# Moving four small ScalarE copies forward within each pair of a count-and-sum stage

**Profile.** The page is one execution under the profiler, slowest core; times in us unless marked ns, Lnnn a source line. Parts: engine busy times, 40 slices in busy tenths (PEclk is TensorE's granted clock), DMA queues, the critical chain, the costliest instruction groups (busy, mean ns, idle before and its releaser), DMA issues. The chain is left out here.

```text
span 2150.1 us, 42386 instructions
## 1 busy us (share of the span) xinstructions
PE 1895.8 (88%) x17277; PEld 1663.3 (77%) x17277; DVE 1196.0 (56%) x2265; ACT 907.5 (42%) x1880; POOL 1315.1 (61%) x1115
## 2 busy tenths in 40 slices
PE   0149999999899899897999999996989999999997
PEld 0138888888788788676898988885668999999964
DVE  6789899998899799363234344445531011111158
ACT  6559898998799789462000000001310000000043
POOL 3258888788878884111777777771127777777610
PEclk9999999999999999997999999997989999999998
DMA  4334444544554354104887878770068787878502
GB/s 121 94 131 193 189 190 185 205 187 167 197 195 186 146 196 194 61 0 190 326 316 276 313 270 305 283 268 6 0 238 316 291 310 293 307 287 306 203 14 47
DMA packets 73836, 430.20 MB, mean 200 GB/s; under 512 B 33879, under 2 KB 38000, under 8 KB 58928
## 3 DMA queue, kind: packets, MB, share of 16 engines
q1 hardware_dynamic: 35600, 377.48, 44.8%
q0 software_dynamic: 35024, 40.44, 7.3%
q10 hardware_dynamic: 3024, 9.64, 1.1%
HBM read 289.40 MB, written 138.07 MB: 199 GB/s over the span
## 5 line engine op out<-in xcount | busy, mean ns | idle before, releaser
L903 POOL DMA_INDIRECT rows<-table_dram,row_idx x1032 | 1246.6, 1208 | 468.6 <-issue 304.6
L1309 PE MATMUL ps_sum<-region,HL 128*128 128x256 fp8e4 x7644 | 888.0, 275 | 10.6 <-DMA region<-counts_dram 5.5
L1309 PEld LDWEIGHTS ps_sum<-region,HL 128*128 128x128 f16 x7644 | 747.3, 99 | 98.2 <-DMA region<-counts_dram 5.8
L1158 ACT ACTIVATE region<-ps_cnt 128x392 uint16<-128x392 f32 x1248 | 600.1, 514 | 89.9 <-PE ps_cnt L1196 78.5
L1175 PE MATMUL ps_out<-region,HL 128*128 128x256 fp8e4 x3822 | 631.8, 274 | 1.6 <-ACT sums_t L1112 1.6
L1196 PE MATMUL ps_cnt<-hot_k,hot_l 128*128 128x196 bf16 x2496 | 564.6, 252 | 49.7 <-DVE hot_k L1056 49.7
L1175 PEld LDWEIGHTS ps_out<-region,HL 128*128 128x128 f16 x3822 | 357.5, 98 | 31.2 <-issue 2.3
L1334 ACT ACTIVATE sums_t<-ps_sum 128x256 f32<-128x256 f32 x78 | 29.9, 383 | 767.9 <-PE ps_sum L1309 723.6
L1196 PEld LDWEIGHTS ps_cnt<-hot_k,hot_l 128*128 128x128 bf16 x2496 | 249.6, 100 | 78.5 <-ACT region L1158 47.5
L1056 DVE TENSOR_TENSOR hot_k<-hot_b,weight 128x1600 bf16<-128x1600 bf16 x312 | 294.7, 986 | 1.4 <-PE ps_cnt L1196 1.4
L911 DVE TENSOR_TENSOR hot_g<-rel,iota_k 128x512 f16<-128x512 f16 x258 | 108.9, 424 | 329.3 <-PE ps_g L941 327.9
(11 more groups left out here) (191 smaller groups left out, 1322.4 us busy)
## 6 DMA issues: line engine op xcount, KB each, us to landing
region<-counts_dram SPq DMA_DIRECT2D x76, 3136.0 KB
counts_dram<-region SPq DMA_DIRECT2D x39, 3136.0 KB, 10.3
rows<-table_dram,row_idx POOLq DMA_INDIRECT x1032
table_dram<-HL ACTq DMA_DIRECT2D x21, 448.0 KB, 7.5
out_dram<-X SPq DMA_DIRECT2D x13, 224.0 KB
region<-row_first_in SPq DMA_DIRECT2D x1, 832.0 KB, 4.5
region<-edge_rows_in,row_of POOLq DMA_INDIRECT x25, 3.7
region<-edge_rows_in SPq DMA_DIRECT2D x1, 345.0 KB
```

Of the source, the lines that this page charges most:

```text
L903: nc.gpsimd.indirect_dma_start(out=rows[:, TB * k + i, :], out_offset=None, in_=self.table, in_offset=bass.IndirectOffsetOnAxis(ap=row_idx ...
L1158: nc.scalar.activation(duo_out(buffer(j), d), duo_in(d), ACT.Copy).then_inc(evicted, 1)
L1309: mm = nc.tensor.matmul(ps_sum[:, t % 2, 0:DP], HL[:, h, :], counts8[slot(t)][:, h, :], start=h == 0, stop=h == NB - 1)
```

**Old kernel.**

| What | Value |
|---|---|
| Time before, median of 3 | 2156.57 us (2145.8 to 2158.29) |
| The profiled execution: its own time, its span | 2151.88 us, 2150.1 us |
| 320 to 520 us: PE, DVE, ACT, POOL busy of 200 us | 188.11, 180.39, 178.88, 163.97 us |
| Granted TensorE clock, 320 to 520 us | 1.00 |
| Indirect DMAs on GpSimd, all three sums: number, mean of one | 1032, 1208 ns |
| Indirect DMAs on GpSimd in `first_sum`: number, first and last start | 344, 132.2 and 837.5 us |

**Task.**

```python
def _L0_gnn_ref(X, ei_feat, batch, W_nuc, b_nuc, ...):
    ...
    norm = dinv[src] * dinv[dst]
    def gcn(h, W, b):
        m = (h @ W)[src] * norm[:, None]
        return jax.ops.segment_sum(m, dst, num_segments=N) + b
...
def _L1_gnn_ref(node_features, edge_index, ...):
    y = _mlp3(node_features[source], WM1, bM1, WM2, bM2, WM3, bM3)
    z = jax.ops.segment_sum(y, destination, num_segments=node_features.shape[0])
...
x = _layernorm(x + _L0_gnn_ref(...), axis=-1)
x = _layernorm(x + _L1_gnn_ref(...), axis=-1)
```

**Patch.** The four activations that widen the tables of pair j + 1 are issued ahead of evictions d = 1, 4, 7 and 10 of pair j, where they were issued ahead of d = 8, 14, 20 and 26. Their number, order and content stay the same. `copy_pair` stays at d = 3 and `copy_gathered` at d = 6.

```diff
                                 if d == LAG // DUO + 2 and j >= 2:
                                     copy_gathered(j - 2)
-                                if d >= 8 and d % 6 == 2 and j + 1 < ND:
-                                    expand(j + 1, d // 6 - 1)
+                                if d < 12 and d % 3 == 1 and j + 1 < ND:
+                                    expand(j + 1, d // 3)
                                 act.wait_ge(duos_made, DUOS * j + d + 1)
                                 nc.scalar.activation(duo_out(buffer(j), d), duo_in(d), ACT.Copy).then_inc(evicted, 1)
```

**Predicted.** Four engines were taken as nearly level, with TensorE's operand wait on the path and GpSimd's gathers capping the gain. 32 us gained, less 12 to gathers and 10 to evictions, made 10 us faster: 2147 us, between 2128 and 2165.

**Effect.** The edit saved 2.8% of the run time.

| | before | after |
|---|---|---|
| Median time, us | 2152.21 | 2092.3 |
| Lowest and highest, us | 2145.8 and 2158.29 | 2091.75 and 2093.41 |
| Span of the profiled execution, us | 2150.1 | 2090.9 |
| Last eviction of `first_sum` starts at, us | 863.2 | 809.4 |

The ratio after to before is 0.9723, with a 95% interval of 0.9688 to 0.9757: the change saves 59.9 us. The forecast was 2147 us, between 2128 and 2165. Of the 59.2 us between the two spans, 53.8 us are there by the last eviction of the first sum.

What follows compares the result with a forecast made beforehand.

Steps and rivals of the forecast that it cites:

- TensorE's wait for operands: First-sum stage: TensorE stands still for each pair's first operands, 0.85 us times 38 pairs, 32 us at most to gain.
- TensorE's wait for rows: First-sum stage: TensorE already waits 16.3 us for gathered rows, and this wait was expected to get longer.
- the gathers cap the gain at about 17 us: GpSimd's indirect DMAs and their issue fill 635 of 650 us, capping the gain at about 17 us, probably lower.
- 12 us were to be lost: The part of the 32 us gain expected to be given back to GpSimd's gathers: 12 us.
- TensorE's wait for evictions should grow, about 10 us: Four 402 ns activations in the first eleven evictions delay ScalarE, adding 0.2 to 0.3 us a pair, about 10 us.
- The gross term: TensorE's wait for operands, 32 us gained before anything is given back to gathers or evictions.
- the two costs that did not come: Gain expected to be given back in the first sum: 12 us to gathers, 10 us to evictions.

**Why the prediction was wrong.**

**The main cause.** The change saved 59.9 us. In the kernel before, VectorE could not begin the next pair until ScalarE's fourth widening, ahead of eviction 26 of 32. VectorE was by then out of work, and the four operations that it needs before TensorE's first operands are there (3.10 us from the start of the first to the end of the fourth) did not fit in the evictions left. TensorE stood still for 0.85 us in each pair. This is about half of the gain, 30 us. The other half, 25 to 30 us, came by way of the gathers: single indirect DMAs of GpSimd were held up for up to 11.55 us, TensorE then waited for rows and ran on at a lower clock, and with the change such DMAs are gone. Moved to eviction 10, the fourth widening holds nobody up. With the first three moved and the fourth left where it was the kernel took 2142.08 us against 2146.22 before; with all four moved to evictions 8, 12, 16 and 20 it took 2089.11. So it is the time of the fourth alone that counts. It decides both halves of the gain: with the fourth left in its place 30 DMAs of over 2.5 us remained (150 to 850 us), with all four at 8 to 20 there was none.

**Right as a term, wrong as a cap.** The prediction priced TensorE's wait for operands at 0.85 us in 38 pairs, 32 us. With GpSimd's fetches left out of both kernels the change was worth 30.2 us (2120.94 to 2090.72). But it called this the most that could be gained. TensorE's wait for rows, 14.6 us of 600, was taken as something that could only grow.

**Wrong: "the gathers cap the gain at about 17 us".** This is the step that failed most, and it had the wrong sign. The prediction took GpSimd's 1742 ns for an indirect DMA as a fixed cost of a busy VectorE: 635 of 650 us were filled, so a shorter stage would only wait longer for rows. But the mean was made by few: from 150 to 850 us, 28 DMAs of 332 took 196 us together, up to 11.55 us each. They were held up by an unbroken run of VectorE operations with both inputs in SBUF, not by VectorE's busy share: each of the 28 ended 0.81 to 0.82 us after such a run did, at a pause of VectorE (23) or at its one operation with an input in PSUM (5). In the changed kernel VectorE is busier (583.51 us of 600 against 533.48), yet the longest DMA took 1.99 us and the mean was 1234 ns; GpSimd went from nearly no slack to 127.3 us of waiting for TensorE. TensorE's wait for rows, 14.6 us of 600 before, went to nothing. So the gathers gave about 25 to 30 us where 12 us were to be lost. By the traces of the kernel before with and without the fetches, 14.0 us of it is TensorE's wait for rows, and 9.1 us is that TensorE was busy longer with the same matmuls. It ran at the 1.2 GHz level for 13.6 us beside three of those waits, which by an estimate (half of 13.6) is up to 6.8 us; the rest is open. That they cost the kernel before about 25 us was shown twice: without the fetches it took 2120.94 us, and with the fetches but one pause of VectorE in each pair 2120.51 us, against 2146.22 and 2142.34. The spread of the durations could have warned: in the first sum the minimum of these DMAs was 940 ns, the median 1272 and the longest 11552, which no uniform slowdown gives.

The Trainium skill's page "SBUF — State Buffer", section "SBUF: two separate sides", says that a DMA issued from GpSimd can be starved because VectorE, while it runs an operation in a two-port mode, keeps GpSimd from writing descriptors, and that GpSimd is blocked rather than slowed down. The traces agree with blocking: the DMA that began at 697.62 us ended 0.82 us after VectorE's run did, and the one at 463.63 us 0.81 us after the run ahead of a pause of 0.03 us. The same page's section "Who interferes with whom" says that `tensor_tensor` has no two-port mode, that with both inputs in SBUF it contends only with a GpSimd instruction that reads SBUF, and infers that it does not stall DMAs. Here the ten operations from 697.44 to 705.19 us are all `tensor_tensor` with both inputs in SBUF, and the DMA was held, so for these indirect DMAs the measurement decides against the inference. That holds ended at the operation with an input in PSUM fits the rule on two SBUF inputs; whether it is the DMA's reading of row numbers from SBUF that is held, no run here shows.

Why the changed kernel escapes was not isolated. Its trace shows VectorE waiting briefly for TensorE in most pairs (12.4 us in 42 times, a pause inside the run), and GpSimd starting its batches at TensorE's release instead of one after the other. The start phase alone is not enough for a long DMA: in the kernel before, six that began 0.18 to 0.19 us into a VectorE operation of the same kind (`hot_l`), with the same overlaps around them, took 1.85 us, and with the widenings at 8 to 20 many that began 0.12 to 0.18 us into one took 1.87 to 1.92 us. What decides is open.

**Wrong: TensorE's wait for evictions should grow, about 10 us.** It fell from 35.3 to 1.8 us in 600. The prediction read that wait (once a pair, 1.1 us) as ScalarE being too slow. It was the wait for operands, seen a second time: the kernel's waits stand ahead of a weight load (PEld) and its matmul (PE) alike, and in the kernel before all 32 of these waits from 150 to 750 us end 0.03 us ahead of a wait of the matmuls for `hot_k`. One of them:

```profile
709.79 0.10 PEld L1196 LDWEIGHTS ps_cnt<-hot_k,hot_l 128*128 128x128 bf16 x1 [1.06 <-ACT region L1158]
709.82 0.24 PE L1196 MATMUL ps_cnt<-hot_k,hot_l 128*128 128x196 bf16 x1 [0.81 <-DVE hot_k L1056]
```

The eviction that TensorE needs at that point, four duos back, had ended at 708.35 us. So there was no wait for ScalarE to grow. ScalarE itself lost 65.3 us of 600 waiting for TensorE, 19.2 after the change. It was then busy for 571.39 us of 600 with evictions and widenings, and TensorE hardly waited for it. Nor is 514 ns what an eviction costs ScalarE: they overlap, and follow one another at 0.49 us. Crowding the four widenings into the first eleven evictions costs nothing that can be told: 2092.3 us at a ratio of 0.9723, spread over evictions 8 to 20 it is 2089.11 at 0.9739.

**The range.** The range was 2128 to 2165 us. Its low end left no room for the 25 us of the gathers. The gross term alone, with nothing given back, gives 2156.57 - 32 = 2125 us, already below it: the range rested wholly on the two costs that did not come.

**What to carry to other kernels.**

When an engine prepares small operands for the next stage of another, what counts is when the last of them is ready; the deadline is the moment at which the consumer could start at the earliest, and earlier than that gains nothing. When several engines run nearly level, take the idle time of the one engine that carries the stage as the gross gain, and do not subtract the busy shares of the others as if they were fixed. When two engines or queues show a wait once in each round, look whether it is one stop seen twice before it is priced twice. Look at the minimum, median and longest duration of a group before its mean is used as a cost: a mean far above the median is a stall with a cause of its own, and such a stall may go with the change, or be broken by a pause that costs almost nothing.

**What the runs showed of the hardware.**

An unbroken run of VectorE's 16-bit operations with two inputs in SBUF can hold up a single indirect DMA of GpSimd for 8.4 us, across ten operations (697.44 to 705.19 us in the kernel before). It ended 0.82 us after the run did. An overlap of 0.09 us turned into a gap of 0.03 us was enough to end the hold: the DMA at 463.63 us took 4.13 us, where most such took 8.4 in the kernel before. An operation of VectorE with one input in PSUM (f32, 0.28 us) ended it too, without any gap: the DMA at 642.08 us took 4.47 us. Whether the PSUM input, the type or the length does it was not tested. In the kernel before and in the one with the added pause, all 62 DMAs over 2.5 us (150 to 850 us) ended 0.81 to 0.82 us after the last operation ahead of one or the other.

In this kernel TensorE paid twice for standing still. With the last widening three evictions later and the fetches left out, it was idle for 60.4 us more and also busy for 33.7 us more with the same 6797 matmuls, at a mean granted clock of 0.95 instead of 1.00.

Kernels with the long DMAs also scatter more, though no run shows that the DMAs are the cause: the kernel before took from 2133.24 to 2158.04 us on one chip, the same kernel without the fetches from 2117.54 to 2122.35, and the changed kernel from 2091.75 to 2093.41.
